# The causal mask of a sequence's first tile: two TensorE matmuls, or one VectorE add

### What does this kernel compute?

```python
xn = _layernorm(x, axis=-1)                      # x: (16, 512, 128)
...
q = _rms_norm(q) * qk_gain
k = _rms_norm(k)
...                                              # q, k, v cut in chunks of C = 64
mask = jnp.tril(jnp.ones((C, C), bool))
scores = jnp.einsum('bhntd,bhnsd->bhnts', q, k) / math.sqrt(DK)
scores = jnp.where(mask, scores, -jnp.inf)
attn = jax.nn.softmax(scores, axis=-1)
y_in = jnp.einsum('bhnts,bhnsd->bhntd', attn, v)
...                                              # y_cross: the state carried over chunks
y = (y_in + y_cross).reshape(Bs, H, Tp, DV).transpose(0, 2, 1, 3).reshape(Bs, Tp, H * DV)
s = y @ Wo.T
...
x = x + s * g                                    # g = silu of the feed-forward part
```

### What was edited?

The list of tiles whose mask VectorE adds takes in tile 0, and so the list of tiles whose mask TensorE writes is empty. The matmuls with `mask16` are no longer issued. The scores of tile 0 are written without accumulation, as in the other tiles. The count that VectorE waits for after its add follows from the length of the list.

```diff
         V_BEFORE_EXP = (0, 3)
-        DVE_MASKS = (1, 2, 3)
+        DVE_MASKS = (0, 1, 2, 3)
         PE_MASKS = tuple(j for j in range(NT) if j not in DVE_MASKS)
```

### Where does the old version spend its time?

One profiled execution on the slowest core, in us unless ns is written; L12 is line 12 of the kernel. 1 busy time (PEld: TensorE's weight loads), 2 busy tenths in 40 slices (PEclk: granted clock), 3 DMA queues, 4 the chain that ended last, 5 costly groups with the idle time before them and its releaser, 6 DMA issues.

```text
span 1103.6 us, 22343 instructions
## 1 busy us (share of the span) xinstructions
PE 1014.1 (92%) x6764; PEld 848.5 (77%) x6780; DVE 826.1 (75%) x1753; ACT 835.7 (76%) x3225; POOL 588.9 (53%) x530
## 2 busy tenths in 40 slices
PE   6899899999899999899998999899898998999985
PEld 5688787778778787787777878678786887877775
DVE  5587877878687786877858787677875878777664
ACT  4878778888688877778767788677786787778761
POOL 4365655646456564555636456265554646556461
PEclk9999999999999999999989999999999999999997
DMA  4000001000010000000001010010100000000000
GB/s 122 1 11 1 29 1 30 1 11 20 3 29 1 20 11 3 29 1 30 1 2 30 1 30 1 2 30 1 30 1 16 17 1 20 1 21 1 11 11 10
DMA packets 29749, 16.39 MB, mean 15 GB/s; under 512 B 1464, under 2 KB 29504, under 8 KB 29632
## 3 DMA queue, kind: packets, MB, share of 16 engines
q1 hardware_dynamic: 29632, 14.89, 4.7%
HBM read 10.69 MB, written 4.19 MB: 13 GB/s over the span
## 4 chain that ended last, share of the span: by engine, by line
PE 41%; issue 23%; DVE 20%; POOL 13%; ACT 1%; SPq 1%; POOLq 0%; DMA 0%; DVEq 0%; ACTq 0%
PE PJ L412 15%; PE OUT L456 6%; DVE xn L859 6%; POOL att L1188 5%; PE SC L444 5%; PE SC L578 4%; POOL v_lo L1162 4%; PE OUT L463 3%; DVE own L1021 2%; DVE own L1022 2%; POOL r_l1p L1166 2%; DVE own L1030 2%; PE BK L435 2%; DVE res L910 2%; DVE total L1051 2%
## 5 line engine op out<-in xcount | busy, mean ns | idle before, releaser
L719 ACT ACTIVATE wqk_in<-PJ 128x128 f32<-128x128 f32 x1024 | 271.5, 301 | 26.0 <-PE PJ L412 23.4
L719 ACT ACTIVATION_READ_ACCUMULATOR wqk_in<-PJ 128x1 f32 x1024 | 234.0, 233 | 0.0
L412 PE MATMUL PJ<-w_hi,xT_hi 128*128 128x512 f32 x384 | 187.3, 488 | 21.5 <-issue 14.2
L1188 POOL TENSOR_TENSOR att<-own,inv_total 64x512 f32<-64x512 f32 x64 | 87.8, 1372 | 154.7 <-DVE inv_total L1055 153.4
L412 PE MATMUL PJ<-w_hi,xT_lo 128*128 128x512 f32 x384 | 154.1, 401 | 0.0
L412 PE MATMUL PJ<-w_lo,xT_hi 128*128 128x512 f32 x384 | 153.3, 399 | 0.0
L993 DVE TENSOR_TENSOR p_q<-p_raw,BK 128x512 f32<-128x512 f32 x128 | 82.3, 684 | 85.8 <-PE BK L435 85.8
L1162 POOL TENSOR_TENSOR v_lo<-wv_in,v_hi 128x512 fp32r<-128x512 f32 x96 | 122.1, 1294 | 41.9 <-ACT v_hi L644 41.9
L1173 POOL TENSOR_TENSOR woT<-woT,decay 128x512 f32<-128x512 f32 x64 | 79.3, 1259 | 114.1 <-PE OUT L463 114.1
L456 PE MATMUL OUT<-attT,vp 128*128 128x128 f32 x1024 | 132.5, 284 | 0.0
L1151 POOL TENSOR_TENSOR wo_in<-p_q,q_decay 128x512 f32<-128x512 f32 x96 | 111.7, 1185 | 36.8 <-DVE p_q L993 36.6
(11 more groups left out here) (160 smaller groups left out, 2327.3 us busy)
## 6 DMA issues: line engine op xcount, KB each, us to landing
xs<-in_x SPq DMA_DIRECT2D x16, 256.0 KB, 2.7
y<-in_x SPq DMA_DIRECT2D x16, 256.0 KB, 2.7
out<-y SPq DMA_DIRECT2D x16, 256.0 KB, 2.3
wqk_in<-in_Wq SPq DMA_DIRECT2D x1, 512.0 KB, 4.6
wqk_in<-in_Wk SPq DMA_DIRECT2D x1, 512.0 KB, 5.8
wo_in<-in_Wo SPq DMA_DIRECT2D x1, 512.0 KB, 4.5
wv_in<-in_Wv SPq DMA_DIRECT2D x1, 512.0 KB, 5.8
ffn_in<-in_Wr SPq DMA_DIRECT2D x1, 64.0 KB
```

Of the source, the lines that this page charges most:

```text
L412: last = pe.matmul(pb[:, :], lhsT, rhs, start=(i == 0), stop=(i == len(hi_lo_pairs) - 1))
L719: last = act.activation(squared[:, k * HB + i, :], PJ[k % 2][:, i * D:(i + 1) * D], ACT.Square, accum_out=ssq[b][:, k * HB + i:k * HB + i ...
L1188: pool.tensor_tensor(att[b][CH:P, :, CH:P], own[b][CH:P, :, :], inv_total[b][CH:P, :].rearrange("p (h o) -> p h o", o=1) .broadcast_to([CH ...
```

### What were the times without the change?

| | before |
|---|---|
| time, median of 3 runs | 1105.34 us (1105.32 to 1105.49) |
| the profiled execution, its time | 1105.39 us |
| its span in the trace | 1103.6 us |
| mean granted TensorE clock | 0.986 of full speed |
| TensorE matmul busy | 1014.1 us, 92% |
| TensorE weight load busy | 848.5 us, 77% |
| VectorE busy | 826.1 us, 75% |
| ScalarE busy | 835.7 us, 76% |
| GpSimd busy | 588.9 us, 53% |

### What was expected?

Tile 0 of each sequence was taken to be bound by a relay across engines ending at TensorE's turn. Add 0.72 less matmuls 0.45 gives 0.27 us, times 16 sequences 4.3 us: forecast 1109.7 us, range 1107.0 to 1112.5 us.

### What happened to the run time?

Run time stayed within half a per cent, up by 0.45%.

The changed kernel takes 1110.27 us (median of 9 runs, 1106.41 to 1114.22) against 1105.32 us before (9 runs, 1104.18 to 1106.72). The ratio is 1.0045, with a 95% interval of 1.0028 to 1.0062: slower by about 5 us (3.1 to 6.9 us).

The account below looks back on a forecast made before the run.

Parts of the forecast that it names:

- The time saved on TensorE: Tile 0 of each sequence: without two mask matmuls, 0.22 us apart, the scores can start about 0.45 us earlier.
- The cost of the add: VectorE in tile 0: the mask add over 128x512, between scores and subtraction, takes 0.685 us, about 0.72 us with its gap.
- No slack in later links: From subtraction through exponential and logarithm to TensorE's turn: nothing absorbs the delay, so 0.27 us per sequence arrives at the turn.
- strongest way to the other side: ScalarE's queue holds the exponential, VectorE's add mostly hidden: up to 0.2 us gained per sequence, 1102 us; faster by over 0.2%: 0.09.
- The sum: All 16 sequences are shifted one after the other, by 0.27 us each: 4.3 us longer in total.
- Where the saved TensorE time goes: TensorE in each sequence: the time saved ends up as longer idle time before the turn of the attention tile.

### Why was the prediction right?

**The main cause.** The kernel is slower because VectorE's add stands on the same relay as the matmuls that it replaces, and is longer there. The relay is the row of dependent steps in a sequence's first tile: scores, maximum, subtraction, exponential, logarithm, normalising, and TensorE's turn of the attention tile. Per sequence the two matmuls took 0.48 us of it and the add takes 0.69 us. That is shown by two runs: without any mask in the first tile a sequence took 64.16 us instead of 64.64 us, and with both the matmuls and the add 65.33 us. The change has 64.91 us, 0.27 us more than before, in both of its profiles. With the two matmuls put back on TensorE in a place off the relay a sequence took 64.92 us, so it isn't TensorE's lesser work that costs.

**The time saved on TensorE, forecast as 0.45 us.** Right: VectorE's wait for the scores fell from 1.41 to 0.96 us. That VectorE had been idle there was no help for the add, since the add needs the very scores that VectorE waited for.

**The cost of the add, forecast as 0.72 us from the same instruction in the other tiles.** Right: 0.72 us from its start to that of the next instruction. The Trainium skill, page "VectorE: DVE Perf Modes", section "The TRN2 errata — SBUF-src ops pay a fixed extra latency per instruction", gives for an fp32 add of two tensors with N elements in each partition a time of (N + 151) / 0.96 ns, and 691 ns for 512 elements; the trace has 684 ns and agrees within about 1%. By the formula of the Trainium skill an add of 256 elements would take 424 ns, an estimate; the run with the add over half of the heads showed 415 ns.

**No slack in later links.** Right, but in part by luck. The delay of 0.27 us reached the exponential (6.66 to 6.92 us, counted from VectorE's product of the finished sequence before) and the turn (12.11 to 12.37 us) whole. The prediction read from the rows that ScalarE waited for VectorE's subtraction before the change. They don't show that: the exponential had no wait, and ScalarE's copy of a projection ended at 508.30 us, the subtraction at 508.21 us, so both inputs came at once. With the change the copy moved up by 0.46 us with TensorE and the subtraction came 0.27 us later, and ScalarE waited 0.67 us. Had that copy ended later than the subtraction, a part of the add would have been hidden behind it; the prediction had named this near tie as its strongest way to the other side.

**The sum, forecast as 16 x 0.27 = 4.3 us.** Nearly right for the relay, and a little short of the measured 5 us, whose interval (3.1 to 6.9 us) holds it. In the first sequence TensorE waits for a step of ScalarE (`k_rms`) ahead of the scores, 1.05 us before and 1.09 us after. There the missing matmuls brought the scores only 0.06 us forward (43.86 to 43.80 us), and the subtraction came 0.67 us late (46.49 to 47.16 us). With 15 x 0.27 us for the others the relay gives 4.7 us. The spans of the two profiles are 4.1 us apart. The rest is in the clock: the five sequences in which the kernel's loop jumps back to its start took 69.34 us in the mean before and 69.22 us after, 0.39 us each less than the relay gives (two of the five jumps kept the full clock after the change, none before), and one other sequence took 1.3 us more: 4.7 - 5 x 0.39 + 1.3 = 4.1 us.

**Where the saved TensorE time goes, forecast as longer idle time before the turn.** Wrong in the place. The wait before the turn kept its length, 1.14 and 1.12 us. The idle time appeared three matmuls earlier, in the wait for ScalarE's copy of a projection, which went from 0.23 to 0.95 us: that copy comes behind the exponential in ScalarE's queue and so was late as well.

**The strongest other side, that ScalarE's queue holds the exponential and the add is mostly hidden, 1102 us.** It fell: with both the matmuls and the add a sequence grew by 0.69 us, so nothing of the add was hidden.

**What the prediction did not have: the spread.** The changed kernel's runs lie between 1106.41 and 1114.22 us, those of before between 1104.18 and 1106.72 us. The forecast priced undisturbed sequences alone. The run with the add over half of the heads shows what that leaves out: its undisturbed sequences took 64.64 us, no more than before, and yet its median was 1110.10 us. In its execution of 1116.28 us the granted clock fell to half behind two waits of TensorE close together, 0.69 and 1.13 us, at a cost of 1.4 us in each of four sequences, and more was lost where the loop jumps back to its start, at its back edge. The median result of the change hangs little on this: its nine runs have a median mean clock of 0.985, as the eleven runs of before that were timed with the experiments. At a mean clock of 0.985 the change took 1111.01 and 1111.21 us and the kernel before 1106.11 and 1107.30 us; at 0.986 to 0.987 the change took 1109.45 and 1109.46 us and the kernel before 1105.01 to 1105.39 us.

**What stays open.** Why the lower clock came more often with the half add (0.974 to 0.982 in six of seven runs) and with both the matmuls and the add (0.976 to 0.980) than with the change is not settled; the second profile of the change had the same waits and no such stretch in tile 1. The profiles hold a hint. The clock fell at the turn of tile 1 only in kernels where TensorE's wait just ahead of it had grown to about 0.7 us or more: once and not at all in the two profiles of the change, once with both the matmuls and the add, once and five times in the two with the half add. It never did in the one profile each of the kernel before, the one without any mask and the one with the matmuls put back into the wait, where that wait is mostly 0.2 to 0.5 us. No run was made to test this. With the two matmuls put back into the wait the mean clocks were 0.981 to 0.991 and the time 1111.60 us, so filling a part of the wait won nothing that could be seen.

### What carries over to other kernels?

A work item moved from a busy engine to a less busy one gains or loses only the difference of the two times if both places are links of the same chain; compare how long each takes on the chain, not how full the engines are. Idle time before an engine's input arrives can't be used for work that needs this input. Where two inputs of a step come at the same moment, delaying either one costs in full, and both have to come earlier for a gain. A good price list is a pair of kernels, one with the item in neither place and one with it in both: here -0.48 and +0.69 us per sequence, and the sum of the two gave the growth of a sequence (0.27 us) to within 0.06 us.

### What did the runs show of the hardware that had not been expected?

TensorE's granted clock fell from 2.4 to 1.2 GHz in the midst of a kernel that keeps TensorE 91% busy, behind two waits of about 1 us each. In the changed kernel, stretches of 3 us (busy time of TensorE, granted clock, DMA share, GB/s):

```profile
576.00:579.00 3.00, 3.00 (x14) 1.00 0.00 0
579.00:582.00 3.00, 2.24 (x11) 1.00 0.00 0
582.00:585.00 3.00, 1.69 (x7) 0.82 0.09 27
585.00:588.00 3.00, 3.00 (x22) 0.61 0.39 121
588.00:591.00 3.00, 3.00 (x24) 1.00 0.13 36
```

TensorE had waited 0.94 us and then 1.12 us before the turn at 584.27 us, and the sequence took 1.3 us longer (66.22 us from 571.90 to 638.12 us). In the same profile the other sequences with the same two waits kept the full clock. The Trainium skill, page "TensorE: Matmul & The Clock Gate", section "What's actually happening", says that the clock is set by how busy the engine has recently been and names two states, 1.2 and 2.4 GHz; the traces agree with both levels (1.00 and 0.50, with the turn at 1.06 and 1.94 us). Here the clock fell behind two short waits close together; whether it did changed from sequence to sequence and from execution to execution.

The usual place of a fall is the loop's back edge. TensorE stands still there for 2.6 to 3.2 us, and at 36 of the 40 back edges in the eight profiles the granted clock fell to 0.50. The fall shown above came next behind one: TensorE had stood still for 2.86 us until 565.28 us, and the clock had been at 0.50 from 567 to 570 us and at 1.00 again from 571 us on. The four falls in the loop of the half-add kernel came next behind a back edge too, but three others, two with the half add and one with both the matmuls and the add, came ahead of the first back edge. Whether a back edge makes such a fall likelier was not tested.

The half add took 0.415 us against 0.685 us for the whole one, so if the time grows evenly with the size, 0.145 us of an add of this kind (2 x 0.415 - 0.685, an estimate from these two sizes) doesn't depend on it.
